# 64x32 TensorE tiles on four-row slabs for the two 3x3 convolutions of a four-block network

**Trace summary.** One profiled execution on the slowest core, in us unless ns is written; L12 is line 12 of the kernel. 1 busy time (PEld: TensorE's weight loads), 2 busy tenths in 40 slices (PEclk: granted clock), 3 DMA queues, 4 the chain that ended last, 5 costly groups with the idle time before them and its releaser, 6 DMA issues.

```text
span 946.8 us, 9275 instructions
## 1 busy us (share of the span) xinstructions
PE 821.2 (87%) x2377; PEld 396.0 (42%) x2377; DVE 741.6 (78%) x1264; ACT 597.4 (63%) x1105; POOL 226.9 (24%) x296
## 2 busy tenths in 40 slices
PE   1658786888999899998999899989999898979993
PEld 1423433343444445453545344444545353524331
DVE  2644674857989788988989798988888689877994
ACT  0020212566777768686777768686869477978883
POOL 2030234111522115121512142121511122131000
PEclk9988887989999999999999999999999999999997
DMA  5425432514120320205020311123020202001201
GB/s 98 78 38 90 85 50 61 95 27 68 14 54 25 59 41 17 61 17 81 11 66 11 65 22 43 34 48 50 17 62 19 46 18 61 17 17 33 63 17 44
DMA packets 68751, 43.18 MB, mean 46 GB/s; under 512 B 5602, under 2 KB 62306, under 8 KB 68722
## 3 DMA queue, kind: packets, MB, share of 16 engines
q1 hardware_dynamic: 66976, 42.57, 23.6%
q10 hardware_dynamic: 1746, 0.27, 0.3%
HBM read 9.67 MB, written 8.39 MB: 19 GB/s over the span
## 4 chain that ended last, share of the span: by engine, by line
PE 40%; DVE 25%; ACT 11%; DMA 10%; issue 5%; SPq 5%; POOL 2%; DVEq 0%; ACTq 0%; POOLq 0%
PE pz L696 21%; PE pc L640 7%; DVE g L891 6%; DMA xs<-in_x_dram 5%; ACT u L582 4%; DMA halo<-y 4%; DVE bn L812 3%; SPq L392 3%; ACT u L574 3%; PE pc L665 3%; DVE box_sum L928 3%; PE pc L655 3%; DVE u L887 3%; DVE box_sum L943 2%; PE pc L668 2%
## 5 line engine op out<-in xcount | busy, mean ns | idle before, releaser
L574 ACT ACTIVATE u<-pz 128x512 f32<-128x512 f32 x472 | 277.9, 595 | 180.8 <-PE pz L696 141.2
L696 PE MATMUL pz<-g,wT 128*128 128x512 f32 x768 | 363.3, 613 | 8.8 <-DVE g L891 8.2
L891 DVE SCALAR_TENSOR_TENSOR g<-u,pz 128x512 f32<-128x512 f32 x476 | 308.3, 682 | 72.8 <-ACT u L582 69.4
L582 ACT ACTIVATE u<-u 128x512 f32<-128x512 f32 x472 | 286.5, 635 | 1.3
L696 PEld LDWEIGHTS pz<-g,wT 128*128 128x128 f32 x768 | 145.7, 195 | 199.2 <-issue 127.1
L812 DVE BATCH_NORM_STATS2 bn<-xs 128x6 f32 (+1 forms) x128 | 87.1, 688 | 29.9 <-DMA xs<-in_x_dram 20.0
L655 PE MATMUL pc<-y,t 128*128 128x512 f32 x192 | 93.0, 622 | 8.0 <-DVE t L362 8.0
L665 PE MATMUL pc<-y,t 128*128 128x512 f32 x192 | 93.5, 625 | 2.4 <-ACT y L548 2.4
L692 PE MATMUL pz<-stack,w1T 128*128 128x512 f32 x256 | 80.4, 443 | 14.3 <-DMA stack<-near_rest 11.2
L459 POOL TENSOR_TENSOR st<-nv,con 128x1 f32<-128x1 f32 x32 | 17.9, 559 | 262.2 <-DVE nv L832 262.2
L471 POOL TENSOR_TENSOR near_part<-box_sum,near_part 128x512 fp32r<-128x512 f32 x32 | 40.9, 1288 | 148.5 <-ACT near_part L563 148.5
(11 more groups left out here) (108 smaller groups left out, 730.4 us busy)
## 6 DMA issues: line engine op xcount, KB each, us to landing
halo<-y SPq DMA_DIRECT2D x96, 120.0 KB, 3.3
xs<-in_x_dram SPq DMA_DIRECT2D x8, 1024.0 KB
stack<-near_rest SPq DMA_DIRECT2D x64, 128.0 KB, 2.3
out_dram<-xs SPq DMA_DIRECT2D x8, 1024.0 KB
stack<-stack SPq DMA_DIRECT2D x32, 128.0 KB, 2.2
halo<-y SPq DMA_DIRECT2D x48, 8.0 KB, 2.7
g<-in_con_late_dram SPq DMA_DIRECT2D x1, 712.0 KB, 10.2
con<-in_con_early_dram SPq DMA_DIRECT2D x1, 272.5 KB, 15.5
```

What stands on the lines that cost most here:

```text
L574: act.activation(u[:, m, :], pz[:, m, :], ACT.Relu, scale=-1.0, bias=0.0).then_inc(relu_done, 1)
L582: act.activation(u[:, m, :], u[:, m, :], ACT.Exp, scale=-1.0).then_inc(exp_done, 1)
L696: pe.matmul(pz[:, m, :], wT[:, l - 1, :], g[:, m, :], start=True, stop=True).then_inc(z_mm, 1)
L891: dve.scalar_tensor_tensor(out=elus(j, q, l)[:, m, :], in0=u[:, m, :], scalar=-1.0, in1=pz[:, m, :], op0=ALU.add, op1=ALU.max).then_inc(g_ ...
```

**Starting point.**

| | before |
|---|---|
| median of 3 runs | 951.59 us (950.04 to 955.53) |
| the profiled execution | 948.61 us, span 946.8 us |
| TensorE busy | 821.2 us, 87% |
| VectorE busy | 741.6 us, 78% |
| ScalarE busy | 597.4 us, 63% |
| GpSimd busy | 226.9 us, 24% |
| mean granted TensorE clock | 0.955 |
| moved by DMA | 43.18 MB |

**Reference program.**

```python
x = x + _L0_conv_ref(_gn(x), w_experts, bias, fc_w, fc_b)  # dense 3x3, 16->16, reflect padding; its weights are a
                                                           # softmax mixture of 3 experts, mixed anew for each sample
x = x + _L1_conv_ref(_gn(x), weight)                       # |x|, depthwise 3x3, zero padding
x = x + _L2_conv_ref(_gn(x), 8)                            # 17x17 box mean, zero padding
x = x + _L3_conv_ref(_gn(x), w1, w2, w3, w4, w5)           # sum of the 8 neighbours, then a 5-layer 64-wide
                                                           # MLP with ELU at each pixel, folded to 16 channels
```

**Change tried.** Both 3x3 convolutions are computed on 64x32 tiles of TensorE. A tile's 64 input partitions are four image rows with all channels, its 32 output partitions are two image rows. `win0` and `win1` hold the shifted copies of the normalized sample that the tiles need, filled by 14 (dense) and 12 (depthwise) DMAs; halo tiles, halo weights and their mixing are gone. Two chunks are computed at once, one into each bank of `pc`, by 24 matmuls (3 taps x 4 output row pairs x 2 chunks). The dense convolution's two pairs stand in layers 0 and 2 of part 0, the depthwise one's in layers 2 and 3 of part 2; the evacuations follow them. `y3` is now the same memory as `y1`, with waits between their users, and the two adds of `near_sums` are done by GpSimd where VectorE did them. The matmul with the negated group matrix is gone; the negation is in GpSimd's second operation of `scales`.

```diff
+WIN = 2 * R * C // 4
...
-        y3 = sb("y3", [P, K, W + 2])
-        halo0 = sb("halo0", [HALO, K, W])
-        halo1 = sb("halo1", [HALO, K, W])
+        y3 = y1
+        win0 = [sb(f"win0_{n}", [P, K, W + 2]) for n in range(2)]
+        win1 = [sb(f"win1_{n}", [P, K, W + 2]) for n in range(2)]
...
-        HALO0 = 12 * 16
-        HALO1 = 6 * 16
+        WIN0 = 14 * 16
+        WIN1 = 12 * 16
...
+        PAIR_AT = ((0, 2), (2, 3))
+        EVAC_AT = (((0,), (2,), (1,), (3,)), ((), (), (0, 2), (1, 3)), ((0,), (1,), (2,), (3,)), ((0,), (1,), (2,), (3,)))
...
             for kh in range(3):
-                for kw in range(3):
-                    ins = eng.tensor_tensor(
-                        tpart[:, kh, kw, :].rearrange("p (r o) -> p r o", o=C),
-                        mixed[:, kh, kw, :].unsqueeze(1).to_broadcast([P, R, C]),
-                        mask[:, kh, :].unsqueeze(2).to_broadcast([P, R, C]), ALU.mult)
-                ins.then_inc(spread_step, 1)
...
+                part = tpart[:, kh - 1, :, :] if kh else t0[:, :, :]
+                eng.tensor_tensor(
+                    part.rearrange("p b (r o) -> p b r o", o=C),
+                    mixed[:, kh, :, :].unsqueeze(2).to_broadcast([P, 3, 2, C]),
+                    mask[:, kh, :].unsqueeze(1).unsqueeze(3).to_broadcast([P, 3, 2, C]), ALU.mult).then_inc(spread_step, 1)
...
+        def around(y, win, h, last):
+
+            a, b = h * WIN, WIN - h * WIN
+            lo, hi = h * K // 2, (h + 1) * K // 2
+            first, end = max(lo, 1), min(hi, K - 1)
+            if last:
+                return [(win[1][b + 3 * C:b + 4 * C, lo:end], y[0:C, lo + 1:end + 1])]
+            return [(win[0][b:b + WIN, lo:hi], y[C:5 * C, lo:hi]),
+                    (win[1][a:a + WIN, lo:hi], y[3 * C:7 * C, lo:hi]),
+                    (win[0][a + C:a + WIN, lo:hi], y[0:3 * C, lo:hi]),
+                    (win[0][a:a + C, first:hi], y[7 * C:P, first - 1:hi - 1]),
+                    (win[1][b:b + 3 * C, lo:hi], y[5 * C:P, lo:hi])]
...
+            def windows0(i):
 
                 sp.wait_ge(y0_written, 3 * i + 3)
...
+                for h in range(2):
+                    for dst, rows in around(y0, win0, h, False) + around(y0, win0, h, True):
+                        sp.dma_start(dst, rows).then_inc(win0_in, 16)
+                sp.dma_start(win0[0][0:C, 0:1], y0[C:2 * C, 0:1]).then_inc(win0_in, 16)
+                sp.dma_start(win0[1][3 * C:4 * C, K - 1:K], y0[6 * C:7 * C, K - 1:K]).then_inc(win0_in, 16)
+
+            def windows1(i):
+
+                for h in range(2):
+                    sp.wait_ge(y1_written, 2 * i + h + 1)
+                    for dst, rows in around(y1, win1, h, False):
+                        sp.dma_start(dst, rows).then_inc(win1_in, 16)
+                for h in range(2):
+                    for dst, rows in around(y1, win1, h, True):
+                        sp.dma_start(dst, rows).then_inc(win1_in, 16)
...
                 if late:
-                    for c in range(Q):
-                        lower_near(t, c)
+                    near_sums(t, 0)
+                    near_sums(t, 1)
+                    lower_near(t, 0)
+                    near_sums(t, 2)
+                    lower_near(t, 1)
+                    near_sums(t, 3)
+                    lower_near(t, 2)
+                    lower_near(t, 3)
...
             def normal1(i, half):
                 act.wait_ge(norm_step[1], i * NORM + NORM)
+                if not (isinstance(i, int) and i < 2):
+                    act.wait_ge(conv_evac[3], Q * (i - 1))
...
-                    for kw in range(3):
-                        pe.matmul(o, t0[:, kw, :], blocks(y0, j)[:, :, kw:kw + W], start=kw == 0, stop=False)
-                    if j == 0:
-                        pe.wait_ge(halo0_in, HALO0 * i + HALO0)
-                    last = pe.matmul(o, th0[:, :], blocks(halo0, j), start=False, stop=True)
...
+            def conv_pair(i, k, n, last_conv):
+
+                if n:
+                    pe.wait_ge(conv_evac[k], Q * i + 2)
+                elif last_conv:
+                    pe.wait_ge(conv_evac[last_conv[0]], Q * last_conv[1] + Q)
...
+                mat, win = (t1, win1) if k else (t0, win0)
+                for kw in range(3):
+                    for m in range(4):
+                        for h in range(2):
+                            rows = slice((m + h) % 2 * WIN, (m + h) % 2 * WIN + WIN)
+                            last = pe.matmul(pc[2 * C * m:2 * C * m + 2 * C, h, :], mat[rows, kw, :],
+                                             blocks(win[m // 2], n + 2 * h)[rows, :, kw:kw + W], start=kw == 0, stop=kw == 2)
                 last.then_inc(conv_mm[k], 1)
...
             def normal3(i):
                 dve.wait_ge(norm_step[3], i * NORM + NORM)
+                if not (isinstance(i, int) and i == B - 1):
+                    dve.wait_ge(win1_in, WIN1 * (i + 2))
```

More of the change, by code:

```diff
@@ L31 @@
 EPS = 1e-5
-HALO = 6 * C
+WIN = 2 * R * C // 4
+ORDER = (0, 2, 1, 3)
 LAYERS = 4
@@ L44, in _constants @@
     same = c[None, :] == c[:, None]
-    hk = np.arange(P) % (2 * C)
-    below, hc = np.divmod(hk, C)
-    edge = np.where(below, R - 1, 0)[:, None]
+    row = np.arange(P) // C % 4
+    o, oc = np.divmod(np.arange(2 * C), C)
     early = [("group", (c[None, :] // 2 == c[:, None] // 2) / (2 * R)),
-             ("neg_group", (c[None, :] // 2 == c[:, None] // 2) / (-2.0 * R)),
              ("chan", same / R),
              ("neg_half", np.full((P, 1), -0.5)),
-             ("tap_mask", np.stack([np.arange(R)[None, :] == r[:, None] - kh + 1 for kh in range(3)], 1)),
-             ("halo_mask", edge == np.arange(R)[None, :]),
+             ("tap_mask", np.stack([np.arange(2)[None, :] == row[:, None] - kh for kh in range(3)], 1)),
              ("ones", np.ones((P, P)))]
     channel = [("spread", np.arange(C)[:, None] == c[None, :])]
-    for n in range(6):
-        h = np.arange(HALO)[None, :]
-        channel.append((f"spread_halo{n}", (h // C == n) & (h % C == np.arange(C)[:, None])))
     late = [("ident", np.eye(P))]
     for kh in range(3):
-        late.append((f"tap{kh}", same & (dr == 1 - kh)))
-    late.append(("halo_tap", (hc[:, None] == c[None, :]) & (edge == r[None, :])))
+        late.append((f"tap{kh}", (c[:, None] == oc[None, :]) & (row[:, None] == o[None, :] + kh)))
     late += [("box_above", same & (dr <= 0)), ("box_own", same), ("box_below", same & (dr >= 0))]
@@ L68, in _constants @@
              ("near_below", same & (dr == R - 1))]
-    o = np.arange(P) % HID
-    late.append(("fold", (o // 32 * 8 + o % 8)[:, None] == np.arange(C)[None, :]))
+    f = np.arange(P) % HID
+    late.append(("fold", (f // 32 * 8 + f % 8)[:, None] == np.arange(C)[None, :]))
     tables = []
@@ L142, in build @@
         wc = sb("wc", [P, EXPERTS, C, 9])
-        wh = sb("wh", [HALO, EXPERTS, C])
         wmix = sb("wmix", [P, 2, C * 9])
[L145 to L148, removed]
+        t0 = sb("t0", [P, 3, 2 * C])
+        tpart = sb("tpart", [P, 2, 3, 2 * C])
         wd = sb("wd", [P, 9])
-        wdh = sb("wdh", [HALO, 1])
-        t1 = sb("t1", [P, 3, P])
-        th1 = sb("th1", [HALO, P])
+        t1 = sb("t1", [P, 3, 2 * C])
         bias0 = sb("bias0", [P, 1])
@@ L162, in build @@
         bn = [sb(f"bn{k}", [P, Q, 6]) for k in range(4)]
[L164 to L167, removed]
+        stat = sb("stat", [P, 4, 9])
+        ms = [stat[:, k, 0:2] for k in range(4)]
+        gs = [stat[:, k, 2:5] for k in range(4)]
+        nv = [stat[:, k, 5:7] for k in range(4)]
+        st = [stat[:, k, 7:9] for k in range(4)]
         pooled = sb("pooled", [C, 1])
@@ L206, in build @@
         stack_in = sem("stack_in")
-        halo0_in = sem("halo0_in")
-        halo1_in = sem("halo1_in")
+        win0_in = sem("win0_in")
+        win1_in = sem("win1_in")
         conv_mm = [sem(f"conv_mm{k}") for k in range(4)]
@@ L250, in build @@
         ROUTE = 6
-        MIX = 6
-        SPREAD = 6
-        HALO0 = 12 * 16
-        HALO1 = 6 * 16
+        MIX = 3
+        SPREAD = 5
+        WIN0 = 14 * 16
+        WIN1 = 12 * 16
         LOAD = 16
@@ new lines, in spread @@
+            eng.wait_ge(spread_step, i * SPREAD + 2)
+            eng.tensor_tensor(t0[:, :, :], t0[:, :, :], tpart[:, 0, :, :], ALU.add).then_inc(spread_step, 1)
+            eng.wait_ge(spread_step, i * SPREAD + 4)
+            eng.tensor_tensor(t0[:, :, :], t0[:, :, :], tpart[:, 1, :, :], ALU.add).then_inc(spread_step, 1)
+        def around(y, win, h, last):
[9 more added lines that the diff above has]
+                    (win[1][b:b + 3 * C, lo:hi], y[5 * C:P, lo:hi])]
@@ L373, in _ @@
             sp.dma_start(tables[0], con_early).then_inc(s_early, 16)
-            def halos0(i):
+            def windows0(i):
                 sp.wait_ge(y0_written, 3 * i + 3)
-                for kw in range(3):
[L378 to L392, removed]
+                for h in range(2):
```

(123 more changed lines are left out.)

3 lines of the change are left out of this document (removed).

**Outcome.** New time over old: 0.9578, so faster.

The changed kernel takes 913.32 us (median of 4 runs, 909.54 to 914.36). The kernel before, run beside it, takes 952.92 us. The ratio is 0.9578, with a 95% interval of 0.9536 to 0.9619: 4.2% faster. The profiled executions are 948.61 us before (span 946.8) and 913.93 us after (span 912.1).

The account below looks back on a forecast made before the run. The prediction took TensorE to set the pace in a steady round. Savings of 7 us a round, 42 over six full rounds, plus 7 net in the two rounds ahead gave 951.6 - 49 = 902 us, range 872 to 930.

Parts of the forecast that it names:

- TensorE sets the pace in a steady round: Steady round: TensorE is busy 89.9 of 95 us, ahead of VectorE at 82.7 and ScalarE at 69.7 us.
- A pair of chunks takes about 2.8 us if both row halves of the array overlap: Both 3x3 convolutions: 24 matmuls on eight tiles take three taps x 0.86, about 2.8 us with starts; four pairs 11 us.
- The rival, in which the weight loads run one behind another and double this: Convolution pairs: serial weight loads make pairs take about twice as long, time about 918 us; no chance of its own given.
- Part 2 gives back about 5 us a round: Part 2 of each full round: falls from TensorE's 28 us to ScalarE's 22 or 23, about 5 us.
- Part 0 gives back about 2 us a round: Part 0 of each full round: VectorE's work of about 26 us against TensorE's 28 lets about 2 us come back.
- The two rounds ahead of the MLP save 7 us net: Two rounds ahead: about 8 us saved per exposed convolution, less longer waits for windows and GpSimd's near sums; 7 us net.
- The depthwise windows land late and hold VectorE's norm, which would make the kernel slower: Full rounds: late windows delay norm, joins and part 3; each loses its gain and 2 us more, about 963 us; slower 0.06.
- The sum: Whole kernel: 42 us over six full rounds and 7 us net in the two ahead, 951.6 - 49 = 902 us.

**Why the prediction was right in sum and wrong in two of its terms.**

The kernel became 4.2% faster because the two 3x3 convolutions, on 64x32 tiles, hold up the second half of each round less. A full round takes 97.1 us where it took 103.1. The gain stands in part 2, where the depthwise convolution is: 25.3 us against 33.6 in the round shown, with TensorE busy 20.2 us against 29.6. The other parts became a little longer. With the tiles alone (the near sums left on VectorE) the kernel took 925.9 us against 951.2, and a round 97.9; with the near sums alone moved to GpSimd, and the old convolutions, 945.6 us, and a round 101.0. So the tiles with their windows are the main cause. What was not tried apart is which side of them counts: the shorter matmuls, or that TensorE no longer waits for the halo, 3.2 to 4.0 us in each full round (in one of them 3.15, with the matmuls behind it at 5.12 us where the same ones take 3.60 later in the part).

Alone, the tiles bring 25 us and the moved sums 6; together they bring 38. By the medians 7 us come only when both are there, by the profiled executions 4. The rounds do not explain them: there the two gains are 5.2 and 2.2 us alone and 6.1 together. They stand ahead of the MLP, where the delays do not add: it begins 10.7 us later with the tiles alone, 6.0 us later with the sums alone, and 10.0 us later with both.

**The forecast** was 902 us in a range of 872 to 930; 913.3 were measured, against 952.9 before.

**TensorE sets the pace in a steady round.** Right for part 2, by the two runs above, with the open point just named. The forecast took a stretch of 95 us with TensorE busy 89.9 for a round; a round is 102.6 us with 97.5 busy.

**A pair of chunks takes about 2.8 us if both row halves of the array overlap.** Right: 48 half matmuls on eight tiles take 2.81 us at the full clock, where two chunks took 6.9 us before. The rival, in which the weight loads run one behind another and double this, did not happen. "TensorEngine Tiling (Array Packing)" in the Trainium skill, section Tiling Modes, says that tiles operate independently and lists eight of 64x32; the trace agrees. Pairs that ran at a granted clock of 0.50 throughout took 5.4 us, those that ran at it in part 4.2 to 4.5 us.

**Part 2 gives back about 5 us a round.** The mechanism was right, the size too small: part 2 gave back 8.3 us. The forecast let it fall from TensorE's 28 us to ScalarE's 22 or 23. It took 33.6 us before, as TensorE also waited 3.15 us there for the halo and then ran eight matmuls in 5.12 us instead of 3.60; this was left out. It took 25.3 us after, with ScalarE busy 21.2. The forecast gave part 3 nothing; it became 1.3 us longer in the round shown. From the norm in part 2 to the next round, the stretch fell from 51.6 to 43.7 us in the mean of four rounds, by 7.9.

**Part 0 gives back about 2 us a round.** This step failed. It set TensorE's sum against VectorE's 26 us and left out the order of the work: the second pair needs both banks of `pc`, the PSUM tile that the convolutions write, and chunk 2 was taken out only behind the next layer's joins and a scan. TensorE stood still 2.4 us, its granted clock fell to 0.50, the pair took 4.34 us, and the next layer waited behind it. Part 0 took 28.7 us against 28.3, and with a second fall of the clock in part 1 the stretch up to there became 1.8 us longer. With chunk 2 evacuated one layer earlier, and nothing else changed, part 0 took 26.2 us, which is the 2 us of the forecast; full rounds were 3.8 us shorter in the stretch, the pairs took 2.81 us, and the kernel took 896.2 us. The Trainium skill warns of the same in "TensorEngine Tiling (Array Packing)", section Performance Considerations: with faster matmuls the evacuation of PSUM may become the bottleneck. The trace agrees, with the 2.38 us that the pair waited for VectorE. The granted clock was 0.50 in the first 3.17 us of the pair, behind waits of 0.86 and 2.38 us, and 1.00 in its last 1.17 us. "TensorE: Matmul & The Clock Gate" in the Trainium skill, Part 1 on the clock gate, says that a throttled clock is the default and activity releases it; the trace agrees with these figures.

**The two rounds ahead of the MLP save 7 us net.** This step failed, and it is the larger miss: they lost 10.0 us (the MLP's first result at 209.0 us against 199.0). The forecast saw that windows land later than halos and subtracted little for it. It did not look at what stands behind their issues in the same queue. 26 window issues of about 0.6 us each now precede the load of the third sample, where 18 halo issues did, and it starts 9.2 us later; 3.7 of these stand before the issues. VectorE takes that sample's statistics in order ahead of the next evacuation, and the later loads run beside the next windows, which took up to 10.7 us to land. With that one load started before the windows of the depthwise convolution, the MLP began at 200.4 us, windows landed within 5.9 us, and the kernel took 903.9 us. The forecast also charged these rounds for the near sums on GpSimd. They did not cost there: from the norm that they read to the first split behind them it is 18.5 us (137.95 to 156.46) where it was 20.0. Part of the 10 us belongs to the step on part 0: with chunk 2 evacuated earlier the MLP began at 206.0 us.

**The depthwise windows land late and hold VectorE's norm, which would make the kernel slower.** This rival, at 963 us, did not come true in the full rounds: in each of the six the norm starts right behind a join (in the round shown at 528.28 us), without a wait for a window. It did happen once, ahead of the MLP, where VectorE stood idle 9.96 us before the norm until the copy of 10.7 us had landed.

**The sum.** By the profiles the kernel gained 34.7 us where 49 were forecast. The first rounds lost 10.0 us where 7 were to be saved, 17 us too good. The MLP's stretch lost 44.6 us where 42 were forecast for the six full rounds, 2.6 us too bad; that this is so close is luck, as the parts inside it were wrong by amounts that nearly cancel (by the stretches, parts 0 and 1 about 4 us a round too good, parts 2 and 3 about 3 us too bad). The two make the 14 us between 49 and 34.7. The medians differ by 39.6 us, and the forecast started 1.3 us lower than the median beside the changed kernel, so the time came out 11 us above it.

**What to carry to other kernels.**

When TensorE's work becomes shorter, compare not only the sums of the engines in each part but the point in each engine's program order at which the PSUM bank comes free: with two banks filled at once, evacuate both before the next long block. A change that adds DMA issues also moves every transfer behind them in the same queue; follow the loads that are issued next, above all in the rounds where nothing hides them. Cut the profile into parts by landmarks that both programs have, since a correct total can hide a part that grew.

**What the runs showed of the hardware.**

A 64x32 tiling in float32 nearly fills the array: 24 matmuls of 512 columns on eight tiles take 2.81 us, where 24 on 128x128 would take 20.6 at 0.86 each, an estimate, and an eighth of that is 2.58. Evacuating one chunk a layer earlier shortened the stretch of a full round by 3.8 us, though the second pair started only 1.0 us sooner; the pair went from between 4.18 and 4.51 to 2.81 us, as the granted clock no longer fell ahead of it. A 1 MB load of the third sample took 14.45 us behind 26 window copies, and at most 12.84 us behind 18 smaller halo copies in the kernel before (76.41 to 89.25 us, where the next load starts); and window copies took up to 10.7 us to land, 5.9 us at most once one load had been issued earlier.
